# Expert weights split into high and low parts in chunks inside the attention loop, with a hand-made SBUF layout

## The diff under test

- GpSimd splits the gate and up weights in 16 chunks of 512 columns, from the end of iteration 4 to iteration 12: SyncE loads a chunk, GpSimd copies it to the high part and subtracts to get the low part, and SyncE stores both to `gu_dram`. The chunks lie where batch 0's transposes were.
- In the last pair of heads SyncE loads `gu_hi`, `gu_lo` and `down_sb` from DRAM into SBUF, a part at a time as the attention's buffers come free. That takes an SBUF layout with hand-set offsets, and the buffers of the expert tiles no longer share the raw weights' place.
- The rounding on ScalarE and both subtractions on VectorE and GpSimd after the attention are gone.
- SyncE issues the store of the normalised rows at the start of its iteration instead of at its end. GpSimd's loop is written out instead of rolled.

```diff
 BIG = 3.0e38
 CONSTS = 15
+ARENA = 161 * 1024
+GU_COLS = 512
+NWEIGHTS = 9
+NGU = E * 2 * F // GU_COLS
+GU_FIRST = 5
+GU_END = GU_FIRST + NGU // 2
...
+        gu_dram = dram("gu_dram", [2, P, E * 2 * F])
...
+        def at(offset, name, shape, dt=F32):
+            return nc.alloc_sbuf_tensor_at(name, shape, dt, offset=arena + offset)
...
+        xt = [[at((8 * b + 4 * part) * K, f"xt{b}_{part}", [P, T], F32R) for part in range(2)] for b in range(NB)]
+        stack_l = [at(own[i], f"stack_l{i}", [P, T], F32R) for i in range(2)]
+        stack_r = [at(own[i] + 4 * K, f"stack_r{i}", [P, T], F32R) for i in range(2)]
+        val_hi = [at(own[i] + 8 * K, f"val_hi{i}", [P, TB, C], F32R) for i in range(2)]
+        val_lo = [at(own[i] + 12 * K, f"val_lo{i}", [P, TB, C], F32R) for i in range(2)]
+        e_hi = [at((48 + 16 * i) * K, f"e_hi{i}", [P, 4, HALF], F32R) for i in range(RING)]
+        e_lo = [at((56 + 16 * i) * K, f"e_lo{i}", [P, 4, HALF], F32R) for i in range(RING)]
+        e_full = at(112 * K, "e_full", [P, 2, 4, HALF])
+        w_all = at(144 * K, "w_all", [P, H, C])
+        ctx_t = at(152 * K, "ctx_t", [P, 2, 2, HALF])
...
+        gu_chunk, gu_chunk_hi, gu_chunk_lo = (at(2 * i * K, name, [P, GU_COLS], dt) for i, (name, dt) in enumerate(
+            (("gu_chunk", F32), ("gu_chunk_hi", F32R), ("gu_chunk_lo", F32R))))
...
-        gu_hi = sb("gu_hi", [P, E, 2 * F], F32R)
-        gu_lo = sb("gu_lo", [P, E, 2 * F], F32R)
-        down_sb = sb("down_sb", [P, E, FB, C])
+        gu_hi = at(24 * K, "gu_hi", [P, E, 2 * F], F32R)
+        gu_lo = at(56 * K, "gu_lo", [P, E, 2 * F], F32R)
+        down_sb = at(88 * K, "down_sb", [P, E, FB, C])
+        back = [at((104 + 16 * k) * K, f"back{k}", [P, NT, C]) for k in range(TOPK)]
+        silu_g, inner, inner_t = ([at((104 + 4 * k + 2 * i) * K, f"{name}{i}", [P, F])[:] for i in range(2)]
+                                  for k, name in enumerate(("silu_g", "inner", "inner_t")))
+        zn = at(136 * K, "zn", [P, NTAIL, C])
...
@@ -411,7 +440,26 @@
                 sp.dma_start(zn_dram[:].rearrange("(m n p) c -> m p n c", p=P, n=RB)[bass.ds(m, 1)].rearrange("a p n c -> (a p) n c"),
                              gate_zn[:]).then_inc(zn_stored, 16)
 
+            gu_raw = gu_w.rearrange("p e f -> p (e f)")
+
+            def chunk_cols(n):
+                return slice(n * GU_COLS, (n + 1) * GU_COLS)
+
+            def store_chunk(n):
+                sp.wait_ge(gu_chunk_low, n + 1)
+                for part, chunk in enumerate((gu_chunk_hi, gu_chunk_lo)):
+                    sp.dma_start(gu_dram[part, :, chunk_cols(n)], chunk[:].bitcast(F32)).then_inc(gu_chunk_stored, 16)
+
+            def load_chunk(n):
+                if n == 0:
+
+                    for par in range(2):
+                        sp.wait_ge(stack_loaded[par], NSTACK * IPB)
+                sp.dma_start(gu_chunk[:], gu_raw[:, chunk_cols(n)]).then_inc(gu_chunk_loaded, 16)
+
             def iteration(it, new_batch):
+                if (m := item(it, it, ROW_LAST)) is not None:
+                    store_rows(m)
                 for par in range(2):
 
                     if new_batch and par == 0:
@@ -424,17 +472,41 @@
                             sp.wait_ge(parts_stored[new_batch], NVAL)
                         need(sp, pv_done, 16 * (it - 1) + 8 * par + 8)
                         load_values(new_batch, par)
-                if (m := item(it, it, ROW_LAST)) is not None:
-                    store_rows(m)
-
+                    if 0 < (n := 2 * (it - GU_FIRST) + par) <= NGU:
+                        store_chunk(n - 1)
+                    if 0 <= n < NGU:
+                        load_chunk(n)
             for it in range(1, ITERS):
                 iteration(it, new_batch=it // IPB if it % IPB == 0 else None)
             store_rows(ITERS - ROW_LAST)
 
 
-            sp.wait_ge(head_added, 4 * NPAIR)
-            sp.dma_start(gu_raw[:], gu_w).then_inc(weights_loaded[0], 16)
-            sp.dma_start(down_sb[:], down_w).then_inc(weights_loaded[1], 16)
+            def load_gu(part, experts):
+                cols = slice(experts.start * 2 * F, experts.stop * 2 * F)
+                sp.dma_start((gu_hi, gu_lo)[part][:, experts, :].rearrange("p e f -> p (e f)").bitcast(F32),
+                             gu_dram[part, :, cols]).then_inc(weights_loaded, 16)
+
+            def load_down(experts):
+                sp.dma_start(down_sb[:, experts], down_w[:, experts]).then_inc(weights_loaded, 16)
+
+
+            sp.wait_ge(gu_chunk_stored, 32 * NGU)
+            sp.wait_ge(stack_loaded[1], NSTACK * ITERS)
+            load_gu(0, slice(0, 2))
+            sp.wait_ge(scores_ready, 8 * (NPAIR - 1))
+            load_gu(0, slice(2, 4))
+            sp.wait_ge(pv_done, 8 * (NPAIR - 1))
+            load_gu(0, slice(4, 6))
+            sp.wait_ge(pv_done, 8 * NPAIR - 3)
+            load_gu(0, slice(6, 8))
+            load_gu(1, slice(0, 2))
+            sp.wait_ge(pv_done, 8 * NPAIR - 2)
+            load_gu(1, slice(2, 6))
+            sp.wait_ge(pv_done, 8 * NPAIR - 1)
+            load_gu(1, slice(6, 8))
+            load_down(slice(0, 4))
+            sp.wait_ge(pv_done, 8 * NPAIR)
+            load_down(slice(4, 8))
 
             for i, n in enumerate((slice(TAIL_GATE, MID), slice(MID, NT))):
                 sp.wait_ge(norm_done, 3 + i)
@@ -536,24 +608,36 @@
                 need(pool, root, before + 1)
                 pool.tensor_tensor(row_rstd[part][:], row_var[part][:], minus_half[:, 0:RB], ALU.pow).then_inc(root, 1)
 
+            def split_chunk(n):
+
+                need(pool, gu_chunk_loaded, 16 * n + 16)
+                need(pool, gu_chunk_stored, 32 * n)
+                pool.tensor_copy(gu_chunk_hi[:], gu_chunk[:]).then_inc(gu_chunk_high, 1)
+                need(pool, gu_chunk_high, n + 1)
+                pool.tensor_tensor(gu_chunk_lo[:], gu_chunk[:], gu_chunk_hi[:], ALU.subtract).then_inc(gu_chunk_low, 1)
+
             def iteration(it, low):
                 if low == 0:
                     more_constants()
                 if (m := item(it, low, 5)) is not None:
                     row_root("mix", mix_step, N_MIX * m + 1, mix_root, 2 * m)
+                if 0 <= (n := 2 * (it - GU_FIRST) + 1) < NGU:
+                    split_chunk(n)
                 if (m := item(it, low, 6)) is not None:
                     row_root("gate", gate_step, N_GATE * m + 3, gate_root, 2 * m)
                 if (m := item(it, low, 4)) is not None:
                     row_root("res", res_step, N_RES * m + 3, res_root, 4 * m)
+                if (m := item(it, low, 4)) is not None:
                     row_root("res", res_step, N_RES * m + 7, res_root, 4 * m + 2)
-
-            each_iteration(pool, iteration)
+                if 0 <= (n := 2 * (it - GU_FIRST) + 2) < NGU:
+                    split_chunk(n)
+
+            for it in range(ITERS):
+                iteration(it, it)
 
 
             for i, n in enumerate(TAIL_ROOTS):
                 root(n, NB + i)
-            pool.wait_ge(gu_hi_ready, 1)
-            pool.tensor_tensor(gu_lo[:, E // 2:, :], gu_raw[:, E // 2:, :], gu_hi[:, E // 2:, :], ALU.subtract).then_inc(gu_lo_pool, 1)
 
             for c in range(NCHUNK):
                 pool.wait_ge(hot_ready, c + 1)
@@ -781,9 +865,7 @@
                 last.then_inc(ids_psum, 1)
 
             pe.wait_ge(slots_ready, 1)
-            pe.wait_ge(gu_lo_ready, 1)
-            pe.wait_ge(gu_lo_pool, 1)
-            pe.wait_ge(weights_loaded[1], 16)
+            pe.wait_ge(weights_loaded, 16 * NWEIGHTS)
 
             packs = [None]
 
@@ -939,9 +1021,6 @@
                     act.activation(z_t_flat[:, i * HALF:i * HALF + cols], ps_s[:, i, 0:cols], ACT.Identity,
                                    bias=ln_sb[:, 2 * which + 1:2 * which + 2], scale=ln_sb[:, 2 * which:2 * which + 1]
                                    ).then_inc(z_t_ready, 1)
-                if which == 0:
-                    act.wait_ge(weights_loaded[0], 16)
-                    act.activation(gu_hi[:], gu_raw[:], ACT.Copy).then_inc(gu_hi_ready, 1)
             act.wait_ge(gap_ready, 1)
             act.activation(comb[1][:], tmp[:], ACT.Exp).then_inc(gap_exp, 1)
 
@@ -1228,9 +1307,7 @@
             normalise(in_zn, acc, slice(TAIL_MIX, MID), next(root_no)).then_inc(norm_done, 1)
             normalise(in_zn, acc, slice(MID, NT), next(root_no)).then_inc(norm_done, 1)
 
-            dve.wait_ge(gu_hi_ready, 1)
-            dve.tensor_tensor(gu_lo[:, 0:E // 2, :], gu_raw[:, 0:E // 2, :], gu_hi[:, 0:E // 2, :], ALU.subtract).then_inc(gu_lo_ready, 1)
-
+            dve.wait_ge(gu_chunk_stored, 32 * NGU)
 
             def over_experts(a):
                 return a.unsqueeze(2).to_broadcast([P, NT, E])
```

More of the change, by code:

```diff
@@ L1 @@
+import math
 import concourse.bass as bass
@@ L140, in build @@
         gate_wt_sb = sb("gate_wt_sb", [P, E])
[L143 to L159, removed]
+        arena = -(-nc.sbuf_base // 64) * 64
+        K = 1024
```

(85 more changed lines are left out.)

## The computation

```python
y = layernorm(x).reshape(b, t, 16, 8).transpose(0, 2, 1, 3)
attn = softmax(einsum('bhtk,bhsk->bhts', y, y) / sqrt(8))
o = einsum('bhts,bsc->bhtc', attn, layernorm(x))      # then all heads side by side
x = x + layernorm(o @ weight)
n = layernorm(x)
h = n + einsum('bsh,oh->bso', layer_norm(n, ln1), attn_w)
t = layer_norm(h, ln2)
logits = t @ gate_w.T ; the two largest of 8, softmax over them: comb
out = sum over e of comb[:, e] * ((silu(t @ gate_proj[e].T) * (t @ up_proj[e].T)) @ down_proj[e].T)
x = x + layernorm(h + out)
```

## Baseline

| | |
|---|---|
| median of 3 runs | 1387.88 us |
| the profiled execution, its own time | 1388.97 us |
| its span in the trace | 1387.1 us |
| TensorE matmul busy | 1242.9 us (90%) |
| VectorE busy | 1108.3 us (80%) |
| ScalarE busy | 1106.8 us (80%) |
| GpSimd busy | 281.5 us (20%) |
| share of TensorE in the chain that ended last | 87% |
| DMA queue of the direct transfers | 63.02 MB, 21.8% of 16 engines' span |

### Profiler output for the unedited kernel

How to read it: one execution, slowest core, us unless ns; L and a number is a source line. 1 busy time by engine, 2 the same in 40 slices (tenths; PEclk the granted TensorE clock), 3 DMA queues, 4 the chain that set the end, 5 groups by cost and what they waited for, 6 DMA issues and landing times.

```text
span 1387.1 us, 22295 instructions
## 1 busy us (share of the span) xinstructions
PE 1242.9 (90%) x6759; PEld 962.7 (69%) x6760; DVE 1108.3 (80%) x2023; ACT 1106.8 (80%) x1004; POOL 281.5 (20%) x321
## 2 busy tenths in 40 slices
PE   2799999999999999999999999999993249999970
PEld 1577777777777777777777777777773238888860
DVE  6888888888899898989889998989887874444338
ACT  5899999999999989999899999999981136666645
POOL 6400000000000000000000000000002465666645
PEclk9999999999999999999999999999997559999995
DMA  7421111232211222122222322122104001111125
GB/s 177 149 42 31 31 30 30 61 71 39 45 32 31 35 61 65 31 40 40 43 40 30 82 43 34 30 34 36 29 5 182 23 12 41 47 46 47 45 63 152
DMA packets 45887, 72.92 MB, mean 53 GB/s; under 512 B 11696, under 2 KB 32304, under 8 KB 45328
## 3 DMA queue, kind: packets, MB, share of 16 engines
q1 hardware_dynamic: 41296, 63.02, 21.8%
q0 software_dynamic: 4544, 9.32, 2.4%
HBM read 25.70 MB, written 11.99 MB: 27 GB/s over the span
## 4 chain that ended last, share of the span: by engine, by line
PE 87%; DVE 8%; ACT 1%; POOL 1%; DMA 1%; issue 1%; SPq 0%; ACTq 0%; DVEq 0%
PE ps_acc L640 37%; PE ps_acc L647 17%; PE ps_acc L661 8%; PE ps_s L616 8%; PE ps_s L825 7%; PE ps_acc L813 4%; PE ps_acc L806 2%; DVE acc L1020 1%; DVE tile_hot L1302 1%; DVE z_t L1300 1%; DVE e_hi L1171 1%; DVE stats L1010 1%; PE ps_acc L833 1%; DMA gu_raw<-back_dram 1%; DVE work L1248 1%
## 5 line engine op out<-in xcount | busy, mean ns | idle before, releaser
L1183 DVE TENSOR_TENSOR e_lo<-e_full,e_hi 128x2048 fp32r<-128x2048 f32 x256 | 586.1, 2290 | 77.4 <-ACT e_hi L922 74.5
L914 ACT ACTIVATE e_full<-ps_s 128x2048 f32<-128x2048 f32 x256 | 482.0, 1883 | 73.6 <-PE ps_s L616 60.8
L640 PE MATMUL ps_acc<-e_hi,val_hi 128*128 128x512 f32 x1024 | 431.1, 421 | 0.0
L640 PE MATMUL ps_acc<-e_hi,val_lo 128*128 128x512 f32 x1024 | 405.3, 396 | 0.0
L922 ACT ACTIVATE e_hi<-e_full 128x1536 fp32r<-128x1536 f32 x256 | 381.0, 1488 | 8.8
L647 PE MATMUL ps_acc<-e_lo,val_hi 128*128 128x512 f32 x1024 | 278.3, 393 | 0.0
L640 PEld LDWEIGHTS ps_acc<-e_hi,val_hi 128*128 128x128 f32 x1024 | 193.0, 189 | 90.9 <-issue 54.7
L647 PEld LDWEIGHTS ps_acc<-e_lo,val_hi 128*128 128x128 f32 x1024 | 192.9, 188 | 45.2
L640 PEld LDWEIGHTS ps_acc<-e_hi,val_lo 128*128 128x128 f32 x1024 | 193.5, 189 | 34.9
L1069 DVE SCALAR_TENSOR_TENSOR acc<-ps_acc,z_inv,acc 128x128 f32 (+1 forms) x512 | 144.0, 344 | 2.3
L1171 DVE CAST e_hi<-e_full 128x512 fp32r<-128x512 f32 x256 | 115.6, 452 | 34.2 <-ACT e_full L914 20.1
(11 more groups left out here) (186 smaller groups left out, 1151.6 us busy)
## 6 DMA issues: line engine op xcount, KB each, us to landing
stack_l<-xt SPq DMA_DIRECT2D x256, 64.0 KB, 2.4
stack_r<-xt SPq DMA_DIRECT2D x256, 64.0 KB, 2.5
gu_raw<-gu_w SPq DMA_DIRECT2D x1, 4096.0 KB, 12.7
val_hi<-xn_dram SPq DMA_DIRECT2D x6, 512.0 KB, 3.3
val_lo<-xn_dram SPq DMA_DIRECT2D x6, 512.0 KB, 4.3
x_sb<-x SPq DMA_DIRECT2D x4, 512.0 KB, 5.8
xn_dram<-e_hi SPq DMA_DIRECT2D x4, 512.0 KB, 4.5
down_sb<-down_w SPq DMA_DIRECT2D x1, 2048.0 KB, 17.2
```

Source lines behind the costliest of these rows:

```text
L640: pe.matmul(ps_acc[half][:, head, :], v[par][:, s, :], e_hi[k % RING][:, u, :], start=(i == 0 and head not in begun), stop=False)
L914: act.activation(e_full[:, k % 2], ps_s[:], ACT.Exp, scale=SCALE).then_inc(exp_done, 1)
L1183: dve.tensor_tensor(lo[:], full, hi[:], ALU.subtract).then_inc(split_done, 1)
```

## Timing with the edit

The kernel now needs 1.0% less time.

The changed kernel takes 1374.15 us (median of 4 runs, 1374.01 to 1374.8) where the kernel before takes 1388.04 us: ratio 0.9900, 95% interval 0.9888 to 0.9913, so 13.9 us less. The profiled execution took 1374.06 us over a span of 1372.3 us.

A forecast was written before the change was run, and what follows sets the result against it. It took TensorE, busy throughout at full clock, to bound the attention loop, and a chain through VectorE's comparison to bound the end of attention. 1387.9 - 6.2 (comparison) + 2 (chunks) = 1383.7 us, range 1380.5 to 1389.

The forecast's parts named there:

- the one on the loop: Attention loop from iteration 4: 16 chunks take 17 to 35 us of VectorE's time, mostly slack; 2 us lost.
- The charge itself: Attention loop: 0.1 us lost in each 1 us of VectorE's delay by the chunks, 2 us in all.
- the way to the other side: Attention loop: each chunk delays VectorE without slack, then exponentials and scores; 16 times 0.7 us lost, 1393 us; slower: 0.14.
- The step on the end of the attention: After attention: the line 1248 comparison waits for GpSimd's weight subtraction; without the splits it costs 0.43 us, 6.17 us gained.

## Looking back

### Why the prediction was wrong

**The main cause of what it missed.** The forecast was 1383.7 us with a range down to 1380.5, and 1374.15 us was measured. It took the new SBUF layout for a means to make room and gave it no term. The layout is half of the gain: in the kernel before, the values began 128 bytes off the high and low parts of the exponentials, counted in remainders of 1024, and in the kernel after they begin at the same remainder. With all large tiles of the attention brought to one remainder in the kernel before, by placing three small tiles behind them, and nothing else changed, it took 1381.35 instead of 1388.62 us, and its last evacuation came at 1038.34 us where the kernel before has it at 1044.94 and the kernel after at 1037.99. With only the values brought to the exponentials it took 1380.73 us. Two of the three kinds of product of 512 columns got 2 to 3 ns shorter (396 to 394 and 393 to 390 ns; the third stayed at 421 ns), and two products of the low part in a row began 227 ns apart instead of 230. TensorE bounds the loop, so nothing hides this: 0.105 us in each interval of four groups, 6.95 us up to the last evacuation. The same shift for all tiles, 32 bytes, did nothing in the kernel before (1389.1 against 1388.43 us) or in the kernel after (1374.19 us), and shifting the high and low parts alone by 32 bytes, which brought them 160 bytes off the values, cost 5.9 us; so what counts is the placement of one operand against the other. It does not settle the size alone: the cost of that last shift grew from 0.03 to 0.09 us per interval from about 370 us on, for a reason that is open. That two reads of TensorE meet in SBUF is a guess. The exponentials' tiles are also written by ScalarE and VectorE meanwhile, and no run tells such an encounter from one of two reads. The period is open too: differences of 0, 128 and 160 bytes were tried, no others.

**The step that failed** is the one on the loop: TensorE is busy in every microsecond there, VectorE and ScalarE have slack, "so most of each delay falls into slack; I charge 0.1 us in each 1 us, 2 us in all". It asked only what the change adds to the loop and took a matmul's length as given. The layout thus stood in the sum at nothing. Instead of 2 us lost the loop gained 6.95 us. The charge itself was a miss as well. The chunks run from 333 to 801 us in the kernel after. In the mean of 30 intervals from about 367 to 836 us, two intervals take 31.25 us there and 31.26 us in the kernel before with the layout put right, which has no chunks (31.47 us in the kernel before). The chunks cost the end nothing, and the way to the other side, in which each of them gives 0.7 us back, did not happen.

**The chunks took less of VectorE than was forecast, and nothing of the end.** These are GpSimd's groups in the kernel after, 300 to 1000 us (busy us, mean ns | idle before), and then VectorE's subtraction of the whole run:

```profile
L617 POOL TENSOR_TENSOR gu_chunk_lo<-gu_chunk,gu_chunk_hi 128x512 fp32r<-128x512 f32 x16 | 26.9, 1678 | 1.3
...
L615 POOL CAST gu_chunk_hi<-gu_chunk 128x512 fp32r<-128x512 f32 x16 | 15.1, 942 | 42.7 <-DMA gu_chunk<-gu_w 42.7
```

```profile
L1262 DVE TENSOR_TENSOR e_lo<-e_full,e_hi 128x2048 fp32r<-128x2048 f32 x256 | 593.9, 2320 | 62.7 <-ACT e_hi L1004 59.2
```

GpSimd's subtraction of a chunk was put at 1.1 us and took 1.33 us in the median, the rounding was put at 1.1 us at most and took 0.61 us. The forecast had 17 to 35 us of VectorE's time for 16 chunks. Against the kernel before with the layout put right, VectorE's subtraction grew from 586.2 to 593.9 us in all and its rounding from 115.8 to 118.4 us: about 10.3 us, 0.64 us a chunk instead of 1.1 to 2.2. Its idle time before the subtraction shrank from 73.3 to 62.7 us, by 10.6 us. The waiting moved from before the instruction into it, and the loop, which TensorE bounds, was no longer for it.

**The step on the end of the attention held.** It said that the comparison after the weights' subtraction waits for GpSimd, and that 6.17 us leave the chain. The comparison went from 6.60 to 0.44 us, and the stretch from the last evacuation to the first expert tile from 92.51 to 86.04 us. With both halves given to VectorE and none to GpSimd, the kernel before got 3.55 us faster with the same work (1384.88 instead of 1388.43 us), and the comparison took 0.42 us. The Trainium skill's page "SBUF — State Buffer", section "SBUF: two separate sides", says that a VectorE operation with two SBUF inputs and a GpSimd operation that reads SBUF take turns for whole instructions, whichever comes first. The trace agrees: GpSimd's subtraction lasted 13.05 us beside a VectorE subtraction of 4.43 us that began 0.05 us earlier, and the comparison ended 0.3 us after GpSimd's.

**The rest.** From the first expert tile to the end 1.4 us are gained in the trace. The kernel before and four variants of it whose code and tiles there are the same took between 249.07 and 249.65 us for this stretch, so up to 0.6 of the 1.4 us can be scatter. The products with the expert weights are shorter too, from the first tile's to the last tile's start 199.1 before and 198.2 us after. The weights' and rows' tiles were brought to one remainder of 512 there, but no run changed that alone, so the cause of this gain is open. The transfers and the reload cost nothing that is seen: the last interval of the loop, under the reload, takes 13.72 us, and 13.71 us in the kernel before with the layout put right. Whether the rows' store at the start of the iteration is worth anything was not tried by itself, and of the loop's 6.95 us the layout alone gives all but 0.35 us.

### What to carry to other kernels

Where TensorE bounds a loop, an edit of the SBUF layout is an edit of its speed: compare the mean ns of the same matmul before and after, and the distance of two marks in a stretch that the rest of the change has not reached, before crediting the gain to moved work. Small tiles between large ones shift all that follow; placing them behind the large ones was worth 7.3 us here. And an elementwise operation of GpSimd is priced by which VectorE instruction waits behind it: one subtraction of 4096 columns beside the chain cost 6.2 us, while 16 roundings and subtractions of 512 columns in a loop bound by TensorE cost nothing.

### What the runs showed of the hardware

- A product of 128x512 (fp32r) took 393 ns in the mean with the low part 128 bytes off the values in remainders of 1024, 396 ns at 160 bytes off (there the low part also stood 32 bytes off the unrounded exponentials), and 390 ns at none; from start to start it was 230, 234 and 227 ns in the median; all at the full granted clock (1.00 in the windows of the loop, the 2.4 GHz level). The Trainium skill's page "TensorE: Matmul & The Clock Gate", section "Step-by-step: what each phase is for", says that TensorE has two independent SBUF read ports, so that loading the next weights does not steal read bandwidth from the running matmul. The trace agrees that the two overlap: in the kernel before, weight loads of 0.19 us begin 0.23 us apart while TensorE is busy without a gap. But the length of the matmul went with where the two operands stand to each other, by up to 1.5%; whether read bandwidth has a part in that no run shows.
- GpSimd's rounding and subtraction of 512 columns took 0.94 and 1.68 us in the mean in the loop, waiting for VectorE included; their medians were 0.61 and 1.33 us.
